# Attention kernel: maxima pieces spread over three PSUM banks and moved between the score products

## The chip, the cores and the metric

The kernel runs on one core of a Trainium2 chip. The metric is the device time of one execution in microseconds. Before the change the median of three runs is 873.17 us (872.11 to 873.54).

## The reference, cut to what matters

A decoder layer over 2048 positions of width 256: a recurrent mixing layer, cross-attention to 1601 context rows with 8 heads of 64, and a routed feed-forward layer. The change touches the attention alone:

```
q = (x @ Wq).reshape(b, n, HEADS, DIM_HEAD).transpose(0, 2, 1, 3)
k = (context @ Wk).reshape(b, m, HEADS, DIM_HEAD).transpose(0, 2, 1, 3)
v = (context @ Wv).reshape(b, m, HEADS, DIM_HEAD).transpose(0, 2, 1, 3)
scores = jnp.einsum('bhnd,bhmd->bhnm', q, k) * scale
attn = jax.nn.softmax(scores, axis=-1)
out = jnp.einsum('bhnm,bhmd->bhnd', attn, v)
return out.transpose(0, 2, 1, 3).reshape(b, n, HIDDEN) @ Wo + bo
```

## The kernel before

The attention is 16 steps, `S` = 0 to 15. A step is one chunk of 512 queries (`c = S // 4`) and one pair of heads (`p = S % 4`). The 1601 keys are 13 tiles, 12 of 128 keys and one of 65.

**Scores.** For each tile and each of the two heads, `score` multiplies K by Q into a bank of `st`. Each head uses 64 rows of TensorE's array, so a product of head 0 and one of head 1 run side by side; such a pair is called a slot here. K and Q are split into a high and a low part, which gives three products (`HIGH`, `LOW_QUERY`, `LOW_KEY`), and a fourth, `MAXIMA`, adds minus the row maximum. For the four tiles of `SEEDED` ScalarE copies the maximum into the bank instead, and the fourth product falls away. `st0` and `st1` take turns, so tile `t` may start when ScalarE has taken the exponential (`exp`, `a_probs`) of tile `t - 2`. GpSimd adds the results up (`accG`); `values` multiplies them by V into the bank `av`.

**Pieces.** The maxima of step `S + 1` are found during step `S`. A `piece` multiplies 128 queries of one head by 512 keys into a bank (`mx0` for head 0, `mx1` for head 1), and VectorE takes the maximum (`piece_maximum`, `v_mx`). There are 13 pieces per head, so 13 pairs and 26 pieces per step; one pair is short: it holds the last 66 columns, of four groups of queries. A piece may start when the piece two before it has been read.

**Order on TensorE in a step.** A transpose of the maxima (`max_transpose`, into `mx1`), the query projection of the next step (`q_proj`, into `misc`), then three runs. Run 0 is tiles 0 to 4, then `sums(S - 1)` into `misc` (the softmax's denominator) and the values of tiles 0 to 2. Run 1 is tiles 5 to 8, then the values of tiles 3 to 8. Run 2 is tiles 9 to 12, then the values of tiles 9 to 12. `PIECE_AT` puts one pair of pieces in each of tiles 1 to 12, so four pairs are in each run; the thirteenth (`LATE_PAIR`) stands between the values of tiles 9 and 10. In steps 4, 8 and 12 an output projection (`output`) follows in two halves. Step 15 has no pieces.

**Other queues.** VectorE does, in order, `max_rows` (writes `M`), `q_low`, the 26 maxima with four divisions (`divide`) among them at the places that `DIVIDE_AFTER` names, then `all_maxima`. ScalarE does `copy_av` of the step before, `q_high`, then the exponentials and seeds. Every queue is in the order written by hand. An instruction that waits holds all behind it on its engine.

Of the kernel before, what the change touches and what calls it, by code (L numbers as in the profile page):

```python
# [40 lines left out]
def before_attention(nc, io, mem):  # L41
# [5 lines left out]
    with ExitStack() as ctx:  # L47
# [337 lines left out]
        def tensor_part(pe):  # L385
# [113 lines left out]
RING = 8  # L499


def at_least(engine, semaphore, count):

    if count > 0:
        engine.wait_ge(semaphore, count)


def attention(nc, io, mem):
# [10 lines left out]
    Q_hi, Q_lo = mem["Q_hi"], mem["Q_lo"]  # L519
    x1T, mxp, nm = mem["x1T"], mem["mxp"], mem["nm"]  # L520
    with ExitStack() as ctx:
# [36 lines left out]
        a_av, p_sum, v_o = sem("a_av"), sem("p_sum"), sem("v_o")  # L558
# [140 lines left out]
        def vector_part(dve):  # L699
# [9 lines left out]

            def piece_maximum(F, n):  # L710
                i, j = piece_of(n)
                h, kn = (n - 1) % 2, MC[j][1]
                dve.wait_ge(p_mx, (F - 1) * PIECES + n)
                if i is None:
                    dve.tensor_reduce(mxp[:, F % 2, h * QT:(h + 1) * QT, j],  # L715
                                      mx[h][:, 0:QT * kn].rearrange("p (i n) -> p i n", i=QT), AX.X, ALU.max).then_inc(v_mx, 1)
                else:
                    dve.tensor_reduce(mxp[:, F % 2, h * QT + i, j:j + 1], mx[h][:, 0:kn], AX.X, ALU.max).then_inc(v_mx, 1)  # L718

            def all_maxima(F):  # L720
                dve.wait_ge(v_mx, F * PIECES)
# [31 lines left out]
            for S in range(STEPS):  # L753
                c, p = divmod(S, PAIRS)
# [39 lines left out]
        def tensor_part(pe):  # L794
# [57 lines left out]
            def tile(S, t, first_piece):  # L852

                parts = 3 if t in SEEDED else 4
# [4 lines left out]
                for slot in range(parts if first_piece is None else parts + 1):  # L859
# [35 lines left out]
            def output(c, half):  # L895

                if half == 0:
                    pe.wait_ge(d_wo, 16)
                    pe.wait_ge(v_o, (c + 1) * PAIRS * DIVS)
                else:  # L900
                    pe.wait_ge(v_mx, ((c + 1) * PAIRS + 1) * PIECES)
                bank = (misc, mx[0])[half]
                for i in (2 * half, 2 * half + 1):
                    for p in range(PAIRS):
                        mm = pe.matmul(bank[:, (i % 2) * D:(i % 2 + 1) * D], oT[:, p, i * P:(i + 1) * P], wo[:, p, :],  # L905
                                       start=(p == 0), stop=(p == PAIRS - 1))
                    mm.then_inc(p_wo, 1)
# [19 lines left out]
            for S in range(STEPS):  # L927
                c, p = divmod(S, PAIRS)
                ahead = S + 1 < STEPS
                if S > 0:  # L930
                    max_transpose(S)
                    if ahead:
                        q_proj(S + 1)
                n = 1
                for run, given in zip(RUNS, VALUES):
                    for t in run:
                        tile(S, t, n if ahead and t in PIECE_AT else None)
                        n += 2 if t in PIECE_AT else 0
                    if run is RUNS[0] and S > 0:
# [3 lines left out]
                    for t in given:
                        if t == LATE_PAIR and ahead:
                            piece(S + 1, n)
                            piece(S + 1, n + 1)
# [1036 lines left out]
```

## Time and profile before

| what | value |
|---|---|
| median of three runs | 873.17 us |
| the profiled execution: its own span | 871.8 us |
| TensorE busy | 846.5 us (97%) |
| VectorE busy | 572.2 us (66%) |
| GpSimd busy | 562.6 us (65%) |
| ScalarE busy | 422.9 us (49%) |
| attention, first to last transpose of the maxima | 101.67 to 598.60 us |
| one ordinary step (297.60 to 329.42) | 31.82 us |
| granted TensorE clock in it | 1.00 |

TensorE's busy share is modelled for overlapping matmuls, so it hides short gaps; the gaps are read from the starts of matmuls that follow each other. In these rows a matmul that was held by a wait starts with its weight load: the next one then follows 0.34 us later instead of 0.23. Starts are in microseconds from the span's start.

### The profile page before, as it was taken

Reading aid. Unit: us, or ns where it says so; the run is one execution under the profiler, and the core shown is the slowest. Engines: PE = TensorE matmul, PEld = TensorE weight load, DVE = VectorE, ACT = ScalarE, POOL = GpSimd, SP = SyncE. Lnnn points to the kernel's source line nnn. Section 1 sums busy time; section 2 is a strip of 40 time slices with the busy share of each in tenths; the row PEclk is TensorE's granted clock in tenths of the full one; section 3 lists DMA queues with packets and bytes.
Section 4 is the critical chain, followed back from the end, with each engine's and each line's share of the span. In section 5 each row is a group of like instructions: output and inputs, shape, how many; then the busy total and the mean of one; then the engine's idle time right before and its main releaser. Section 6 shows DMA issues by size and latency. Waiting matters only on the chain.

```text
span 871.8 us, 12762 instructions
## 1 busy us (share of the span) xinstructions
PE 846.5 (97%) x4670; PEld 497.9 (57%) x4670; DVE 572.2 (66%) x1149; ACT 422.9 (49%) x574; POOL 562.6 (65%) x366
## 2 busy tenths in 40 slices
PE   9998999999999999999999999999999999999994
PEld 4654545545556555555455456454478898885441
DVE  4798857667767677666677675775877845335553
ACT  3254456546545666453665563665555223323332
POOL 0354299898896898896988896989310063433444
PEclk9999999999999999999999999999999999999997
DMA  9213400100000300000110000103289111484420
GB/s 271 73 48 97 143 5 26 50 1 26 26 1 26 95 5 26 26 1 27 50 49 26 23 4 26 49 26 112 89 196 371 61 49 49 151 278 128 126 75 19
DMA packets 61309, 63.77 MB, mean 73 GB/s; under 512 B 4024, under 2 KB 51904, under 8 KB 61248
## 3 DMA queue, kind: packets, MB, share of 16 engines
q1 hardware_dynamic: 55008, 54.81, 20.1%
q0 software_dynamic: 2688, 6.31, 2.0%
q10 hardware_dynamic: 3552, 1.84, 0.7%
q8 instruction: 38, 0.62, 0.3%
q14 instruction: 23, 0.19, 0.1%
HBM read 44.83 MB, written 19.16 MB: 73 GB/s over the span
## 4 chain that ended last, share of the span: by engine, by line
PE 86%; DVE 9%; ACT 2%; issue 1%; POOL 1%; POOLq 0%; DVEq 0%
PE av L874 21%; PE st L847 19%; PE mx L832 9%; PE bg L1488 4%; PE bu L1488 4%; PE bt L1497 4%; PE bgu L1777 3%; ACT probs L665 2%; PE misc L813 2%; PE misc L891 2%; PE bank_a L399 2%; PE bank_a L424 2%; PE bgu L1774 1%; PE br L1497 1%; PE mx L905 1%
## 5 line engine op out<-in xcount | busy, mean ns | idle before, releaser
L643 POOL TENSOR_TENSOR accG<-accG,probs 128x1024 f32<-128x1024 f32 (+1 forms) x170 | 404.6, 2380 | 31.1 <-ACT probs L665 14.3
L665 ACT ACTIVATE probs<-st 128x1024 f32<-128x1024 f32 (+1 forms) x208 | 212.4, 1025 | 137.0 <-PE st L847 135.1
L718 DVE TENSOR_REDUCE mxp<-mx 128x1 f32<-128x512 f32 x360 | 233.0, 686 | 36.4 <-PE mx L832 30.6
L874 PE MATMUL av<-probs,V 128*64 128x512 f32 (+1 forms) x832 | 191.7, 598 | 0.0
L832 PE MATMUL mx<-K_hi,Q_hi 64*128 64x512 f32 (+1 forms) x480 | 156.7, 405 | 2.5 <-DVE mxp L718 0.6
L847 PE MATMUL st<-Q_hi,K_hi 64*128 64x512 f32 (+1 forms) x416 | 124.7, 436 | 1.3 <-ACT probs L665 1.3
L832 PEld LDWEIGHTS mx<-K_hi,Q_hi 64*128 64x128 f32 x480 | 72.0, 184 | 80.2 <-ACT probs L665 23.2
L874 PEld LDWEIGHTS av<-probs,V 128*64 128x64 f32 (+1 forms) x832 | 55.5, 136 | 105.7 <-issue 83.9
L847 PE MATMUL st<-Q_lo,K_hi 64*128 64x512 f32 (+1 forms) x416 | 113.0, 402 | 0.0
L847 PE MATMUL st<-Q_hi,K_lo 64*128 64x512 f32 (+1 forms) x416 | 97.4, 392 | 0.0
L733 DVE RECIPROCAL misc<-misc 128x128 f32<-128x128 f32 x64 | 61.4, 960 | 16.6 <-PE misc L891 16.6
L847 PE MATMUL st<-M,ones_r 64*128 64x512 f32 (+1 forms) x288 | 68.1, 393 | 0.0
L847 PEld LDWEIGHTS st<-Q_hi,K_hi 64*128 64x128 f32 (+1 forms) x416 | 50.8, 180 | 22.3 <-issue 11.4
L670 ACT ACTIVATE st<-seed 128x1024 f32<-128x1024 f32 x64 | 62.9, 1022 | 0.5 <-DMA seed<-scratch_maxima 0.5
L847 PEld LDWEIGHTS st<-Q_lo,K_hi 64*128 64x128 f32 (+1 forms) x416 | 58.9, 181 | 4.2
L643 POOL TENSOR_TENSOR accG<-probs 128x1024 f32<-128x1024 f32 x16 | 38.3, 2395 | 26.8 <-ACT probs L665 26.8
L847 PEld LDWEIGHTS st<-Q_hi,K_lo 64*128 64x128 f32 (+1 forms) x416 | 51.7, 181 | 4.4
L1175 POOL DMA_INDIRECT scratch_sorted_x<-x2s,pos x16 | 17.0, 1061 | 37.6 <-DVE pos L1332 23.7
L715 DVE TENSOR_REDUCE mxp<-mx 128x4 f32<-128x264 f32 x30 | 11.7, 432 | 44.0 <-PE mx L832 44.0
L1488 PE MATMUL bg<-x2T_high,wgate_cut 128*128 128x512 f32 x128 | 40.2, 395 | 0.3 <-DVE h_raw L1358 0.3
L1488 PE MATMUL bu<-x2T_high,wup_cut 128*128 128x512 f32 x128 | 40.0, 394 | 0.0
L675 ACT ACTIVATE o_raw<-av 128x512 f32<-128x512 f32 x16 | 9.6, 597 | 60.8 <-PE av L874 60.8
(260 smaller groups left out, 1346.1 us busy)
## 6 DMA issues: line engine op xcount, KB each, us to landing
seed<-scratch_maxima SPq DMA_DIRECT2D x16, 512.0 KB, 3.8
w_gate_up<-in_gate_up SPq DMA_DIRECT2D x4, 2048.0 KB, 12.4
w_down<-in_down SPq DMA_DIRECT2D x2, 2048.0 KB, 9.8
scratch_sorted_x<-zero SPq DMA_DIRECT2D x6, 514.0 KB, 8.2
xs<-scratch_sorted_x SPq DMA_DIRECT2D x24, 128.5 KB, 2.8
scratch_base<-zero SPq DMA_DIRECT2D x6, 512.0 KB, 8.9
base<-scratch_base SPq DMA_DIRECT2D x24, 128.0 KB, 2.0
xring<-in_x SPq DMA_DIRECT2D x4, 512.0 KB, 9.1
```

The lines of the kernel that those rows point to most:

```text
L399: mm = pe.matmul(banks[n % 2][:], w_in[:, k, e * P:(e + 1) * P], xT[:, k, c * 512:(c + 1) * 512], start=(k == 0), stop=(k == DK - 1))
L643: pool.tensor_tensor(total[0:r], so_far[0:r], probs[0:r, place(S, t)], ALU.add).then_inc(g_add, 1)
L665: act.activation(probs[0:r, place(S, t)], st[g % 2][0:r, :], ACT.Exp, scale=DH ** -0.5).then_inc(a_probs, 1)
L670: act.activation(st[(S * KT + t) % 2][:], seed[:], ACT.Copy).then_inc(a_seed, 1)
L718: dve.tensor_reduce(mxp[:, F % 2, h * QT + i, j:j + 1], mx[h][:, 0:kn], AX.X, ALU.max).then_inc(v_mx, 1)
L733: dve.reciprocal(misc[:, cols], misc[:, cols]).then_inc(v_rsum, 1)
L832: mm = pe.matmul(mx[h][:, a * kn:(a + 1) * kn], Q_hi[F % 2][rows, q * P:(q + 1) * P], K_hi[rows, F % PAIRS, k0:k0 + kn], start=True, stop= ...
L847: mm = pe.matmul(st[g % 2][0:r, h * QC:(h + 1) * QC], w, q, start=(part == 0 and t not in SEEDED), stop=(part == last), skip_group_check=t ...
L874: mm = pe.matmul(av[h * DH:(h + 1) * DH, :], V[0:r, t, (2 * p + h) * DH:(2 * p + h + 1) * DH], probs[0:r, place(S, t), h * QC:(h + 1) * QC ...
L1488: mm = pe.matmul(bank[f % 2][:], wp[:, k, f * P:(f + 1) * P], xp[:, k, cols], start=(k == n == 0), stop=(k == DK - 1 and n == len(products ...
L1497: return pe.matmul(sum_bank(c * QT + i)[:, 0:D], h, (wd_high, wd_low, wd_high)[n][:, f, :], start=(f == n == 0), stop=(f == FK - 1 and n = ...
L1777: pe.matmul(out[0:HALF, 0:cols], rows_T[:, k * P:k * P + HALF], chosen_rows, start=(k == 0), stop=(k == DK - 1))
```

## The change

The pieces no longer have a place per tile but per run: `PIECE_SLOTS` gives for each run and each head the slots that hold a piece. Run 0 gets five pairs, runs 1 and 2 four each, the values none. `PIECE_BANKS` names the bank of each piece: `mx0`, `mx1` and `av` in turn in run 0, `mx0` and `mx1` in run 1, `mx0`, `mx1` and `misc` in run 2. A piece waits until the last piece in its own bank has been read; the first one in a bank waits for what used the bank before. The first value product of a step therefore waits for the last maximum read from `av` (`LAST_IN_AV`, the ninth), and the first half of `output` for the last one read from `misc` (`LAST_IN_MISC`, the twenty-fourth). The wait for a score bank (`place_free`) stands just ahead of a tile's first product, no longer ahead of the piece that opened the tile. The short pair is the tenth (counted from 0: 9) instead of the ninth, and the four divisions come after maxima 10, 10, 16 and 18 instead of 8, 8, 16 and 16.

```diff
-PIECE_AT = {1: (0, 1), 2: (0, 2), 3: (0, 2), 4: (0, 2), 5: (0, 0), 6: (1, 3), 7: (1, 4), 8: (1, 4),
-            9: (0, 1), 10: (0, 1), 11: (0, 2), 12: (0, 2)}
-SHORT = 8
-LATE_PAIR = 10
+PIECE_SLOTS = (((3, 7, 11, 16, 24), (5, 9, 16, 19, 24)),
+               ((0, 7, 9, 15), (2, 4, 12, 17)),
+               ((3, 5, 11, 17), (4, 7, 12, 14)))
...
+SHORT = 9
...
-DIVIDE_AFTER = (8, 8, 16, 16)
+DIVIDE_AFTER = (10, 10, 16, 18)
...
                 if n == 1:
                     pe.wait_ge(a_hi, F)
-                    c, p = divmod(F - 1, PAIRS)
+                before = [k for k in range(1, n) if PIECE_BANK[k - 1] == bank]
+                if before:
+                    pe.wait_ge(v_mx, (F - 1) * PIECES + before[-1])
+                elif bank == "mx0":
                     if p == 1 and c > 0:
                         pe.wait_ge(v_r, c * QT)
-                if n <= 2:
-                    at_least(pe, v_mx, (F - 2) * PIECES + PIECES - 2 + n)
-                if n > 2:
-                    pe.wait_ge(v_mx, (F - 1) * PIECES + n - 2)
+                elif bank == "mx1":
+                    pe.wait_ge(v_mT, F)
+                elif bank == "av":
+                    at_least(pe, a_av, F - 1)
+                else:
+                    pe.wait_ge(v_lo, F)
+                    at_least(pe, v_o, (F - 1) * DIVS)
...
+                for slot in range(len(products) + len(slots[0])):
                     for h in range(2):
-                        if first_piece is None or slot < PIECE_AT[t][h]:
-                            score(S, t, slot, h)
-                        elif slot == PIECE_AT[t][h]:
-                            piece(S + 1, first_piece + h)
-                        else:
-                            score(S, t, slot - 1, h)
+                        if slot in slots[h]:
+                            piece(S + 1, n)
+                            n += 1
+                            continue
+                        t, part = products[given[h]]
+                        if part == HIGH and given[1 - h] <= given[h]:
+                            place_free(S, t)
+                        score(S, t, part, h)
+                        given[h] += 1
...
-                if t == 0:
-                    at_least(pe, a_av, S)
+                if t == 0 and S < STEPS - 1:
+                    pe.wait_ge(v_mx, S * PIECES + LAST_IN_AV)
+                elif t == 0:
+                    pe.wait_ge(a_av, S)
...
+                    pe.wait_ge(v_mx, (c + 1) * PAIRS * PIECES + LAST_IN_MISC)
                     pe.wait_ge(v_o, (c + 1) * PAIRS * DIVS)
```

On TensorE, the end of run 2 and the values after it, before. `K_hi,Q_hi` into `mx` is a piece, into `st` a product of scores; `probs,V` is a value product; 65 columns are the last tile.

```order
L847 MATMUL st0<-Q_hi0,K_lo 65x512 x2
L847 MATMUL st0<-M,ones_r 65x512 x2
L874 MATMUL av<-probs,V 64x512 [waits a_probs]
L874 MATMUL av<-probs,V 64x512
L832 MATMUL mx0<-K_hi,Q_hi1 128x512 [waits v_mx]
L832 MATMUL mx1<-K_hi,Q_hi1 128x512 [waits v_mx]
L874 MATMUL av<-probs,V 64x512 [waits a_probs]
```

The same place now:

```order
L877 MATMUL st0<-Q_hi0,K_lo 65x512
L862 MATMUL mx1<-K_hi,Q_hi1 128x512 [waits v_mx]
L877 MATMUL st0<-M,ones_r 65x512
L914 MATMUL av<-probs,V 64x512 [waits a_probs]
L914 MATMUL av<-probs,V 64x512
L914 MATMUL av<-probs,V 64x512 [waits a_probs]
```

The last pieces stand in the run, beside products, and the values follow each other.

On TensorE, the start of run 2 (tiles 9 and 10), before. The four products of 66 columns are one piece of the short pair.

```order
L832 MATMUL mx0<-K_hi,Q_hi1 128x66 [waits v_mx,a_seed]
L832 MATMUL mx0<-K_hi,Q_hi1 128x66 x3
L847 MATMUL st1<-Q_hi0,K_hi 128x512 x2
L832 MATMUL mx1<-K_hi,Q_hi1 128x66 [waits v_mx]
L832 MATMUL mx1<-K_hi,Q_hi1 128x66 x3
L847 MATMUL st1<-Q_lo0,K_hi 128x512 x2
L847 MATMUL st1<-Q_hi0,K_lo 128x512 x2
L832 MATMUL mx0<-K_hi,Q_hi1 128x512 [waits v_mx,a_seed]
```

The same place now:

```order
L877 MATMUL st1<-Q_hi0,K_hi 128x512 [waits a_seed]
L877 MATMUL st1<-Q_hi0,K_hi 128x512
L877 MATMUL st1<-Q_lo0,K_hi 128x512 x2
L877 MATMUL st1<-Q_hi0,K_lo 128x512 x2
L862 MATMUL mx0<-K_hi,Q_hi1 128x66 [waits v_mx]
L862 MATMUL mx0<-K_hi,Q_hi1 128x66 x3
L877 MATMUL st0<-Q_hi0,K_hi 128x512 [waits a_seed]
L877 MATMUL st0<-Q_hi0,K_hi 128x512
L862 MATMUL mx1<-K_hi,Q_hi1 128x66 [waits v_mx]
```

The three pairs of products of tile 9 come first and the short pair behind them; no piece of 512 columns is left inside tile 9.

On TensorE, the end of run 0 (tile 4), before:

```order
L832 MATMUL mx1<-K_hi,Q_hi1 128x512 [waits v_mx]
L847 MATMUL st0<-Q_hi0,K_lo 128x512 x2
L847 MATMUL st0<-M,ones_r 128x512 x2
L891 MATMUL misc<-accG1,ones 64x512 [waits v_lo,g_add]
L891 MATMUL misc<-accG1,ones 64x512
L874 MATMUL av<-probs,V 64x512 [waits a_av,a_probs]
```

The same place now:

```order
L877 MATMUL st0<-M,ones_r 128x512 x2
L862 MATMUL av<-K_hi,Q_hi1 128x512 [waits v_mx]
L862 MATMUL mx0<-K_hi,Q_hi1 128x512 [waits v_mx]
L931 MATMUL misc<-accG1,ones 64x512 [waits v_lo,g_add]
L931 MATMUL misc<-accG1,ones 64x512
L914 MATMUL av<-probs,V 64x512 [waits v_mx,a_probs]
```

A fifth pair, pieces nine and ten, closes the run, and the first value product waits for VectorE (`v_mx`) where it waited for ScalarE's copy (`a_av`).

## Rows read from the trace of the kernel before

**Rows 1.** The page: busy us, share of the span, instructions of each engine.
```profile
PE 846.5 (97%) x4670; PEld 497.9 (57%) x4670; DVE 572.2 (66%) x1149; ACT 422.9 (49%) x574; POOL 562.6 (65%) x366
```

**Rows 2.** The page: the chain that ended last, shares by engine.
```profile
PE 86%; DVE 9%; ACT 2%; issue 1%; POOL 1%; POOLq 0%; DVEq 0%
```

**Rows 3.** Windows: stretch and length, busy us of PE, PEld, DVE, ACT, POOL, clock.
```profile
101.67:131.18 29.51, 29.35 (x182) 15.27 (x183) 17.80 (x29) 17.68 (x18) 24.31 (x11) 1.00 0.18 54
131.18:163.01 31.83, 31.70 (x192) 16.32 (x191) 22.63 (x37) 18.22 (x19) 28.90 (x13) 1.00 0.06 18
297.60:329.42 31.82, 31.69 (x192) 16.27 (x190) 22.64 (x37) 18.24 (x19) 28.52 (x13) 1.00 0.12 35
```

**Rows 4.** Timeline of TensorE, run 0 of step 6: start, us, line, tiles, count.
```profile
299.58 0.50 PE L847 MATMUL st<-Q_hi,K_hi 64*128 64x512 f32 x2
299.92 0.39 PE L847 MATMUL st<-Q_lo,K_hi 64*128 64x512 f32 x2
300.15 0.40 PE L847 MATMUL st<-Q_hi,K_lo 64*128 64x512 f32 x2
...
301.54 0.40 PE L847 MATMUL st<-M,ones_r 64*128 64x512 f32 x2
301.93 0.50 PE L832 MATMUL mx<-K_hi,Q_hi 64*128 64x512 f32 x1
...
305.65 0.46 PE L847 MATMUL st<-M,ones_r 64*128 64x512 f32 x2
306.04 1.08 PE L891 MATMUL misc<-accG,ones 128*64 128x512 f32 x4
306.95 2.74 PE L874 MATMUL av<-probs,V 128*64 128x512 f32 x12
309.62 0.50 PE L832 MATMUL mx<-K_hi,Q_hi 64*128 64x512 f32 x2
```

**Rows 5.** Timeline of TensorE, late pair of step 5 and step 6's transpose.
```profile
293.43 1.08 PE L874 MATMUL av<-probs,V 128*64 128x512 f32 x4
294.44 0.50 PE L832 MATMUL mx<-K_hi,Q_hi 64*128 64x512 f32 x2
294.87 2.80 PE L874 MATMUL av<-probs,V 128*64 128x512 f32 x12
297.60 0.33 PE L800 MATMUL mx<-ident,nm 128*128 128x128 f32 x1
```

**Rows 6.** Timeline of TensorE, values after run 1, then run 2 of step 6.
```profile
314.63 5.37 PE L874 MATMUL av<-probs,V 128*64 128x512 f32 x24
319.93 0.30 PE L832 MATMUL mx<-K_hi,Q_hi 64*128 64x66 f32 x1
...
321.96 0.43 PE L847 MATMUL st<-Q_hi,K_lo 64*128 64x512 f32 x2
322.52 0.46 PE L832 MATMUL mx<-K_hi,Q_hi 64*128 64x512 f32 x1
...
325.25 1.08 PE L874 MATMUL av<-probs,V 128*64 128x512 f32 x4
```

**Rows 7.** Timeline of ScalarE in step 6; in brackets idle time before, and its releaser.
```profile
299.69 0.60 ACT L649 ACTIVATE Q_hi<-misc 128x512 fp32r<-128x512 f32 x1 [1.37 <-PE misc L813]
300.85 2.18 ACT L665 ACTIVATE probs<-st 128x1024 f32<-128x1024 f32 x2 [0.56 <-PE st L847]
...
304.81 1.03 ACT L665 ACTIVATE probs<-st 128x1024 f32<-128x1024 f32 x1 [0.35 <-PE st L847]
306.15 1.03 ACT L665 ACTIVATE probs<-st 128x1024 f32<-128x1024 f32 x1 [0.31 <-PE st L847]
...
321.41 2.05 ACT L665 ACTIVATE probs<-st 128x1024 f32<-128x1024 f32 x2 [3.81 <-PE st L847]
324.03 1.03 ACT L665 ACTIVATE probs<-st 128x1024 f32<-128x1024 f32 x1 [0.57 <-PE st L847]
```

**Rows 8.** Timeline of ScalarE in the short window 302 to 303.2.
```profile
302.01 1.03 ACT L665 ACTIVATE probs<-st 128x1024 f32<-128x1024 f32 x1
```

**Rows 9.** Timeline of VectorE in step 6.
```profile
300.32 0.69 DVE L708 TENSOR_TENSOR Q_lo<-misc,Q_hi 128x512 fp32r<-128x512 f32 x1 [1.66 <-ACT Q_hi L649]
...
309.37 0.29 DVE L735 TENSOR_TENSOR oT<-o_raw,misc 128x128 f32<-128x128 f32 x1
310.16 5.28 DVE L718 TENSOR_REDUCE mxp<-mx 128x1 f32<-128x512 f32 x8 [0.51 <-PE mx L832]
```

**Rows 10.** Timeline of VectorE in the short window 299.5 to 301.8.
```profile
301.04 1.29 DVE L718 TENSOR_REDUCE mxp<-mx 128x1 f32<-128x512 f32 x2
```

**Rows 11.** One tile's instructions, the maxima: duration ns min/median/max, first and last.
```profile
L718 DVE TENSOR_REDUCE mxp<-mx x360: 678/690/693, 103.6 to 596.6; 128x1 f32<-128x512 f32 x180
```

More of the change, by code:

```diff
@@ L489 @@
 VALUES = (range(0, 3), range(3, 9), range(9, KT))
-PIECE_AT = {1: (0, 1), 2: (0, 2), 3: (0, 2), 4: (0, 2), 5: (0, 0), 6: (1, 3), 7: (1, 4), 8: (1, 4),
-            9: (0, 1), 10: (0, 1), 11: (0, 2), 12: (0, 2)}
-SHORT = 8
-LATE_PAIR = 10
+PIECE_SLOTS = (((3, 7, 11, 16, 24), (5, 9, 16, 19, 24)),
+               ((0, 7, 9, 15), (2, 4, 12, 17)),
+               ((3, 5, 11, 17), (4, 7, 12, 14)))
+PIECE_BANKS = (("mx0", "mx1", "av", "mx0", "mx1", "av", "mx0", "mx1", "av", "mx0"),
+               ("mx0", "mx1", "mx0", "mx1", "mx0", "mx1", "mx0", "mx1"),
+               ("mx0", "mx1", "misc", "mx0", "mx1", "misc", "mx0", "mx1"))
+SHORT = 9
 SEEDED = (5, 6, 9, 10)
 SEEDS_AFTER = {4: (5, 6), 8: (9, 10)}
-DIVIDE_AFTER = (8, 8, 16, 16)
+DIVIDE_AFTER = (10, 10, 16, 18)
 SEEN = {3: 4, 5: 6, 7: 8, 9: 10, 11: 12}
@@ L499, with score_products, piece_heads @@
 RING = 8
+def score_products(run):
+    return [(t, part) for t in run for part in range(3 if t in SEEDED else 4)]
+def piece_heads():
+    order = []
+    for slots in PIECE_SLOTS:
+        order += [h for slot in range(max(max(row) for row in slots) + 1) for h in range(2) if slot in slots[h]]
+    return tuple(order)
+PIECE_HEAD = piece_heads()
+PIECE_BANK = sum(PIECE_BANKS, ())
+LAST_IN_AV = max(n for n in range(PIECES) if PIECE_BANK[n] == "av") + 1
+LAST_IN_MISC = max(n for n in range(PIECES) if PIECE_BANK[n] == "misc") + 1
 def at_least(engine, semaphore, count):
@@ L549, in attention @@
         mx = [ctx.enter_context(nc.psum_tensor(f"mx{i}", [P, QC], F32)) for i in range(2)]
+        piece_banks = {"mx0": mx[0], "mx1": mx[1], "av": av, "misc": misc}
         d_wo, d_x1Tc, d_x1c, d_x2 = sem("d_wo"), sem("d_x1Tc"), sem("d_x1c"), sem("d_x2")
@@ L572, in piece_of @@
         def piece_of(n):
-            k = (n - 1) // 2
+            k = PIECE_HEAD[:n - 1].count(PIECE_HEAD[n - 1])
             whole = len(MC) - 1
@@ L711, in piece_maximum @@
                 i, j = piece_of(n)
-                h, kn = (n - 1) % 2, MC[j][1]
+                h, kn, bank = PIECE_HEAD[n - 1], MC[j][1], piece_banks[PIECE_BANK[n - 1]]
                 dve.wait_ge(p_mx, (F - 1) * PIECES + n)
@@ L715, in piece_maximum @@
                     dve.tensor_reduce(mxp[:, F % 2, h * QT:(h + 1) * QT, j],
-                                      mx[h][:, 0:QT * kn].rearrange("p (i n) -> p i n", i=QT), AX.X, ALU.max).then_inc(v_mx, 1)
+                                      bank[:, 0:QT * kn].rearrange("p (i n) -> p i n", i=QT), AX.X, ALU.max).then_inc(v_mx, 1)
                 else:
-                    dve.tensor_reduce(mxp[:, F % 2, h * QT + i, j:j + 1], mx[h][:, 0:kn], AX.X, ALU.max).then_inc(v_mx, 1)
+                    dve.tensor_reduce(mxp[:, F % 2, h * QT + i, j:j + 1], bank[:, 0:kn], AX.X, ALU.max).then_inc(v_mx, 1)
             def all_maxima(F):
@@ L819, in piece @@
                 i, j = piece_of(n)
-                h, (k0, kn) = (n - 1) % 2, MC[j]
+                h, (k0, kn), bank = PIECE_HEAD[n - 1], MC[j], PIECE_BANK[n - 1]
                 rows = slice(DH * h, DH * h + DH)
+                c, p = divmod(F - 1, PAIRS)
                 if n == 1:
                     pe.wait_ge(a_hi, F)
-                    c, p = divmod(F - 1, PAIRS)
+                before = [k for k in range(1, n) if PIECE_BANK[k - 1] == bank]
+                if before:
+                    pe.wait_ge(v_mx, (F - 1) * PIECES + before[-1])
+                elif bank == "mx0":
                     if p == 1 and c > 0:
                         pe.wait_ge(v_r, c * QT)
-                if n <= 2:
-                    at_least(pe, v_mx, (F - 2) * PIECES + PIECES - 2 + n)
-                if n > 2:
-                    pe.wait_ge(v_mx, (F - 1) * PIECES + n - 2)
+                elif bank == "mx1":
[5 more added lines that the diff above has]
+                    at_least(pe, v_o, (F - 1) * DIVS)
                 for a, q in enumerate(range(QT) if i is None else (i,)):
-                    mm = pe.matmul(mx[h][:, a * kn:(a + 1) * kn], Q_hi[F % 2][rows, q * P:(q + 1) * P],
+                    mm = pe.matmul(piece_banks[bank][:, a * kn:(a + 1) * kn], Q_hi[F % 2][rows, q * P:(q + 1) * P],
                                    K_hi[rows, F % PAIRS, k0:k0 + kn], start=True, stop=True)
@@ L850, in score, with place_free @@
                     mm.then_inc(p_qk, 1)
-            def tile(S, t, first_piece):
-                parts = 3 if t in SEEDED else 4
+            def place_free(S, t):
                 if t in SEEDED:
@@ L858, in tile, with scores @@
                     at_least(pe, a_probs, S * KT + t - 1)
-                for slot in range(parts if first_piece is None else parts + 1):
-                    for h in range(2):
-                        if first_piece is None or slot < PIECE_AT[t][h]:
-                            score(S, t, slot, h)
-                        elif slot == PIECE_AT[t][h]:
-                            piece(S + 1, first_piece + h)
-                        else:
-                            score(S, t, slot - 1, h)
+            def scores(S, r, first_piece):
+                products = score_products(RUNS[r])
+                slots = PIECE_SLOTS[r] if first_piece is not None else ((), ())
+                given, n = [0, 0], first_piece
+                for slot in range(len(products) + len(slots[0])):
+                    for h in range(2):
+                        if slot in slots[h]:
[7 more added lines that the diff above has]
+                        given[h] += 1
             def values(S, t):
@@ L934, in tensor_part @@
                 n = 1
[L935 to L939, printed above, removed]
+                for r in range(len(RUNS)):
+                    scores(S, r, n if ahead else None)
+                    n += len(PIECE_BANKS[r])
+                    if r == 0 and S > 0:
                         sums(S - 1)
-                    if run is RUNS[-1] and p == 0 and c > 0:
+                    if r == len(RUNS) - 1 and p == 0 and c > 0:
                         output(c - 1, 0)
[L943 to L946, printed above, removed]
+                    for t in VALUES[r]:
                         values(S, t)
```

## The prediction

> **What bounds the kernel now.** I read the page first: TensorE is busy for 97% of the span, the next engine for 66% [rows 1], and the chain that ended last runs through TensorE for 86% [rows 2]. The attention's steps are therefore TensorE's order with its gaps. The windows show the size: an ordinary step takes 31.82 us, VectorE works for 22.6 of it, ScalarE for 18.2, GpSimd for 28.5 [rows 3]. Then I read the starts in TensorE's timeline. Where nothing holds it, a slot follows the last after 0.23 us (299.92 to 300.15). After a hold the first slot takes 0.34 (299.58 to 299.92): the weights are loaded only then, 0.11 more [rows 4]. Run 0 has 24 slots, which is 5.52 us at 0.23, but lasts from 299.58 to 306.04, which is 6.46. Run 2 has 17 whole slots, 3.91, and a short pair, and lasts 5.32 (319.93 to 325.25) [rows 6]. So holds and refills cost about 0.9 us in a run.
>
> What holds it is the loop of two score banks. A tile's last pair started at 301.54 and its exponential at 302.01, which is 0.46 later; the exponential takes 1.03; and the held matmul at 301.93 follows the end of the exponential before it, 300.85 + 1.03 = 301.88, by 0.05 [rows 4, 7, 8]. Adding the refill, a tile starts 0.46 + 1.03 + 0.05 + 0.11 = 1.65 us after the last pair of the tile two before it, or later. One tile and its pair of pieces are five slots, 1.15, between them. That is why exponentials stand 1.34 apart (304.81, 306.15) though one takes 1.03 [rows 7].
>
> **The change part by part**, for an ordinary step.
>
> *The late pair leaves the values.* From 293.43 to 297.60 TensorE does four tiles of values and the pair, 4.17 us [rows 5]. Six tiles without a pair take 319.93 - 314.63 = 5.30 [rows 6]; three take 309.62 - 306.95 = 2.67 [rows 4], so one more is (5.30 - 2.67) / 3 = 0.88 and four are 2.67 + 0.88 = 3.55. The difference is the pair itself and two switches between half-array and whole-array matmuls. Value: -0.62.
>
> *Run 0 gets this pair.* I walk its slots with zero at 299.69, when its first product streams. Slot 3, now a piece, needs Q_hi, which ends at 300.29 [rows 7]: 0.60 + 0.16 = 0.76 instead of 0.69. Tile 0 ends with slot 4 at 0.99, its exponential runs 1.45 to 2.48, and tile 2 at slot 10 is held from 2.37 to 2.64. Tile 1 ends at 2.14, exponential 2.60 to 3.63, so one head starts tile 3 at 3.79, the other is one slot behind and loses nothing more. Tile 2 ends at 3.56, exponential 4.02 to 5.05, tile 4 goes from 4.94 to 5.21. The fifth slot from there starts at 5.21 + 4 x 0.23 = 6.13, and the sums follow the start of the last pair by 0.39 (305.65 to 306.04 [rows 4]): 6.52; before, they start at 306.04 - 299.69 = 6.35. Value: +0.15, though a slot costs 0.23: in the order before, three tile boundaries in a row pay a hold and a refill.
>
> The banks do not hold there: VectorE is free at 1.32, after Q_lo (301.01), and takes one maximum per 0.61 (two in 1.29, one is 0.69) [rows 9 to 11]. By that the seventh ends at about 5.75 and the tenth piece needs its bank at 6.13.
>
> *Values wait for the ninth maximum.* This wait is not in the trace. The ninth piece starts at 6.13, its maximum starts 0.43 later (a piece that starts at 309.62, and so streams from 309.73, has its maximum at 310.16 [rows 4, 9]) and ends 0.69 after that, at 7.25; the sums cover TensorE until 6.52 + 0.91 (306.04 to 306.95) = 7.43. Behind this wait stand all the values, run 1 and with it ScalarE. From below it costs nothing, from above a maximum more, 0.61. I take 0.05, since the walk ends within 0.2 of the cover.
>
> *Run 1* keeps 18 slots and two banks. Its first piece is free at once, its third needs the first maximum: 0.43 + 0.69 + 0.16 = 1.28 after the start where its slot comes at 0.92; before, the third piece came at the sixth slot and waited for the same maximum. VectorE's two divisions start some 0.3 us later, but their end at about 10.3 on the walk's clock (before, 309.66 or 9.97 [rows 9]) lies ahead of the first maximum of run 1, at 10.6. Then the exponential of tile 5 holds tile 7, as before. I take 0, with 0.3 to either side.
>
> *Run 2.* Before, the short pair stands ahead of and between tile 9's products, and the first exponential starts at 321.41, 1.37 after the run's first stream at 320.04; tile 11 has to wait for its end, 322.43, and begins at 322.52, 0.56 after the pair before it [rows 6, 7]. Now tile 9's three pairs come first: the last at 0.46, exponential 0.92 to 1.95. The short pair (four loads of 0.11 per head) and tile 10 fill the time to 2.1, so tile 11 starts at 2.11, held by almost nothing. Tile 10 ends at 1.8, exponential 2.26 to 3.29, tile 12 starts at 3.45 instead of 3.26, its fifth slot starts at 4.37, and the values come 0.39 later, at 4.76. Before it is 325.25 - 320.04 = 5.21. Value: -0.45, the least certain term; its bounds are -0.65 (no hold left at tile 12) and 0.
>
> *Other places.* Pieces in `misc` wait for the divisions, which end during the values of run 1, and for Q_lo: nothing. The output in steps 4, 8 and 12 waits for the twenty-fourth maximum, whose piece stands in tile 11; the maximum ends about when the run does: 0 to 0.3, in three steps. GpSimd's additions need 28.5 us of a step [rows 3], so a step of 31 still covers them; this cover is gone if a step fell under 29. No DMA moves by itself, and step 15 has no pieces.
>
> *Sum.* -0.62 + 0.15 + 0.05 + 0 - 0.45 = -0.87 us a step, for steps 1 to 14: -12.2. Step 0 has no sums in run 0 to cover the ninth maximum: its value wait costs some 0.85 (7.35 against 6.52), so it gains under 0.1. For the outputs I add 0.1 in all. Total -12.2: the profiled span of 871.8 would be 859.6. The median stands 1.4 above that span, so 873.17 - 12.2 = 861.0.
>
> **Rivals.**
>
> *Holds only move (866.9).* The slots of run 2 are filled, yet exponentials keep their distance of 1.34 and the gain of 0.45 is lost at tiles 11 and 12. For it: every third and later exponential of a run stands that far apart now [rows 7]. Against it: the first one comes 0.45 earlier by plain order. Then -0.42 a step, 15 steps: -6.3.
>
> *VectorE becomes the bound of run 0 (877).* Ten maxima instead of eight must follow each other there, and the values wait for the ninth. It has 0.2 us of cover. If maxima came 0.76 apart instead of 0.61, the ninth would be 9 x 0.15 = 1.35 late; 1.2 of that shows, against a gain of 0.92 before the wait: +0.28 a step, +4 us. It decides from about 0.73 apart. Against it: over 360 maxima the duration stays within 678 to 693 ns [rows 11]. The Trainium skill, TensorEngine Tiling (Array Packing), section PSUM Bottleneck, says that tiled matmuls speed up TensorE and not the emptying of PSUM, which may then become the limit; by that rule this rival is the outcome. The trace agrees only in part: VectorE has idle time in every step [rows 3].
>
> *More than summed (856.8).* The refill of 0.11 is paid at fewer places, because score products that wait no longer stand behind a waiting piece: 0.3 a step more, -4.2.
>
> That the change does not do what it says is excluded by the order: no piece is left among the values, and the short pair stands behind tile 9.
>
> **How the numbers follow.** Sum as walked 0.63, holds only move 0.18, more than summed 0.12, VectorE bound or another loss of that size 0.07. The likeliest gives 861.0. The range goes from 856.5, the better case, to 867.5, just past the first rival; outside lie the last case and the edges of the others. About 0.2%, 1.75 us, is what a measurement of this kernel can tell from no change. Faster by more than that 0.89, within it 0.04, slower 0.07.
>
> **What would show it.** Ordinary steps of 30.95 us; no piece between values, and four tiles of values in about 3.55; run 0 about 6.5 from first to sums, run 1 unchanged at 5.0, run 2 near 4.8; the first exponential of run 2 about 0.9 after the run's start; the first value product straight behind the sums. Wrong would be a gap ahead of that value product, exponentials of run 2 still ending at 5.3, or a GpSimd that never idles.

## The result, and the profile after

| | before | after |
|---|---|---|
| median | 873.10 us (872.11 to 873.54) | 858.55 us (858.27 to 858.61) |
| ratio | 1 | 0.9832 [0.9818, 0.9846] |
| profiled execution, its span | 871.8 us | 856.7 us |
| first to last transpose of the maxima | 496.93 us | 482.58 us |

The change makes the kernel 14.55 us faster. The attention gives 14.35 of that. The first transpose also comes 0.64 us earlier in this trace, but the change touches nothing ahead of it. Over all the traces of this study it lies anywhere from 100.1 to 101.7 us. One of the six executions of slots_a, a kernel of the table further down, took 2098.79 us in the slow state; its median there is that of the other five (852.61 with it).

The page after, which answers to [rows 1, 2]; the last line is VectorE's maxima out of `mx0` and `mx1` (count, busy us, mean ns, idle before):

```profile
PE 833.5 (97%) x4670; PEld 498.6 (58%) x4670; DVE 562.6 (66%) x1149; ACT 423.0 (49%) x574; POOL 562.2 (66%) x366
...
PE 89%; DVE 7%; issue 1%; ACT 1%; POOL 1%; POOLq 0%; DVEq 0%
...
L741 DVE TENSOR_REDUCE mxp<-mx 128x1 f32<-128x512 f32 x285 | 186.0, 684 | 9.6 <-PE mx L862 8.6
```

The shares have hardly moved, and TensorE still sets the end. A page cannot show what happened here; the windows do (columns as in [rows 3]; steps 0, 1 and 6):

```profile
101.03:130.17 29.14, 28.29 (x182) 15.69 (x182) 17.34 (x29) 17.69 (x18) 23.74 (x10) 1.00 0.17 55
130.17:160.97 30.80, 30.80 (x192) 16.32 (x190) 21.98 (x37) 18.26 (x19) 28.51 (x12) 1.00 0.06 18
291.55:322.37 30.82, 30.82 (x192) 16.25 (x190) 21.99 (x37) 18.25 (x19) 28.51 (x12) 1.00 0.12 35
```

An ordinary step falls from 31.82 to 30.82 us, step 0 from 29.51 to 29.14, and the granted clock is 1.00 in both. 14 times about 1.0 and 0.37 make up the attention's 14.35.

TensorE's timeline of step 6 after, from its first score product to the next transpose (columns as in [rows 4]):

```profile
293.53 0.50 PE L877 MATMUL st<-Q_hi,K_hi 64*128 64x512 f32 x2
...
296.13 0.50 PE L877 MATMUL st<-Q_hi,K_hi 64*128 64x512 f32 x2
...
299.71 0.39 PE L862 MATMUL mx<-K_hi,Q_hi 64*128 64x512 f32 x1
299.72 0.38 PE L862 MATMUL av<-K_hi,Q_hi 64*128 64x512 f32 x1
300.03 1.08 PE L931 MATMUL misc<-accG,ones 128*64 128x512 f32 x4
300.97 2.80 PE L914 MATMUL av<-probs,V 128*64 128x512 f32 x12
303.70 0.49 PE L862 MATMUL mx<-K_hi,Q_hi 64*128 64x512 f32 x1
...
308.72 5.37 PE L914 MATMUL av<-probs,V 128*64 128x512 f32 x24
314.02 0.50 PE L877 MATMUL st<-Q_hi,K_hi 64*128 64x512 f32 x2
...
318.46 0.40 PE L862 MATMUL mx<-K_hi,Q_hi 64*128 64x512 f32 x1
318.78 3.66 PE L914 MATMUL av<-probs,V 128*64 128x512 f32 x16
322.37 0.33 PE L823 MATMUL mx<-ident,nm 128*128 128x128 f32 x1
```

Differences of starts give each part's length. Run 0 is 300.03 - 293.53 = 6.50, run 2 is 318.78 - 314.02 = 4.76, and the last values, now in one piece, are 322.37 - 318.78 = 3.59. Worked out in the same way for step 6 of every kernel of this study (us; the means over steps 1 to 3, 7, 10, 11 and 14, which do the same work, lie within 0.03 of these):

| kernel | run 0 | sums, values 0-2 | run 1 | run 2 | values 9-12 | median | ratio to before |
|---|---|---|---|---|---|---|---|
| before | 6.46 | 3.58 | 5.00 | 5.32 | 4.17 | 873.10 | |
| after | 6.50 | 3.67 | 5.02 | 4.76 | 3.59 | 858.55 | 0.9832 [0.9818, 0.9846] |
| two_banks | 7.51 | 3.59 | 5.03 | 5.64 | 3.59 | 884.85 | 1.0136 [1.0119, 1.0153] |
| no_av | 7.50 | 3.59 | 5.00 | 4.75 | 3.59 | 872.05 | 0.9992 [0.9982, 1.0002] |
| no_misc | 6.53 | 3.67 | 5.01 | 5.64 | 3.59 | 872.27 | 0.9991 [0.9982, 1.0001] |
| wait_early | 6.76 | 3.58 | 5.30 | 5.04 | 3.59 | 869.09 | 0.9957 [0.9940, 0.9973] |
| run2_old | 6.51 | 3.67 | 5.00 | 5.06 | 3.59 | 863.08 | 0.9888 [0.9872, 0.9905] |
| late_only | 7.77 | 3.58 | 5.02 | 5.33 | 3.59 | 883.89 | 1.0134 [1.0117, 1.0151] |
| short_behind | 6.45 | 3.59 | 5.01 | 6.03 | 4.17 | 883.26 | 1.0120 [1.0103, 1.0137] |
| one_more_maximum | 6.95 | 3.66 | 5.02 | 4.75 | 3.59 | 865.53 | 0.9918 [0.9902, 0.9935] |
| step0_misc | 6.52 | 3.66 | 5.03 | 4.75 | 3.59 | 857.78 | 0.9826 [0.9814, 0.9839] |
| slots_a | 6.25 | 3.59 | 4.98 | 4.73 | 3.59 | 852.40 | 0.9764 [0.9752, 0.9777] |
| slots_b | 6.29 | 3.59 | 4.98 | 4.75 | 3.59 | 853.61 | 0.9777 [0.9764, 0.9789] |

In the row of after, the gain sits in two places, run 2 (-0.56) and the last values (-0.58). Run 0 takes a pair more for 0.04 us, where a free slot costs 0.23.

### The profile page after: what moved, and what is told of

Same layout as the page of the kernel before. It is cut to its first block, busy times and chain, and to the rows that moved or that the text cites. A ratio compares the mean times of both kernels' runs of the same rounds, so it can differ in the third digit from the quotient of the medians.

```text
span 856.7 us, 12643 instructions
## 1 busy us (share of the span) xinstructions
PE 833.5 (97%) x4670; PEld 498.6 (58%) x4670; DVE 562.6 (66%) x1149; ACT 423.0 (49%) x574; POOL 562.2 (66%) x366
## 4 chain that ended last, share of the span: by engine, by line
PE 89%; DVE 7%; issue 1%; ACT 1%; POOL 1%; POOLq 0%; DVEq 0%
PE st L877 22%; PE av L914 22%; PE mx L862 6%; PE bg L1525 5%; PE bu L1525 4%; PE bt L1534 4%; PE bgu L1814 3%; PE misc L836 3%; PE misc L931 2%; PE bank_a L399 2%; PE bank_a L424 2%; PE bgu L1811 1%; PE br L1534 1%; PE misc L946 1%; PE mx L946 1%; PE by L1814 1%
## 5 line engine op out<-in xcount | busy, mean ns | idle before, releaser
L741 DVE TENSOR_REDUCE mxp<-mx 128x1 f32<-128x512 f32 x285 | 186.0, 684 | 9.6 <-PE mx L862 8.6
L862 PE MATMUL mx<-K_hi,Q_hi 64*128 64x512 f32 (+1 forms) x405 | 131.5, 367 | 0.0
L877 PE MATMUL st<-Q_hi,K_hi 64*128 64x512 f32 (+1 forms) x416 | 117.0, 453 | 1.3 <-ACT probs L688 1.3
L877 PE MATMUL st<-Q_hi,K_lo 64*128 64x512 f32 (+1 forms) x416 | 108.3, 392 | 0.0
L862 PEld LDWEIGHTS mx<-K_hi,Q_hi 64*128 64x128 f32 x405 | 66.4, 185 | 27.1 <-issue 12.2
L877 PE MATMUL st<-M,ones_r 64*128 64x512 f32 (+1 forms) x288 | 81.0, 396 | 0.0
L877 PEld LDWEIGHTS st<-Q_hi,K_hi 64*128 64x128 f32 (+1 forms) x416 | 47.9, 180 | 51.5 <-ACT probs L688 24.2
L877 PEld LDWEIGHTS st<-Q_hi,K_lo 64*128 64x128 f32 (+1 forms) x416 | 57.2, 181 | 6.8
L877 PEld LDWEIGHTS st<-Q_lo,K_hi 64*128 64x128 f32 (+1 forms) x416 | 54.1, 181 | 2.8
L877 PEld LDWEIGHTS st<-M,ones_r 64*128 64x128 f32 (+1 forms) x288 | 43.4, 179 | 6.3 <-DVE M L726 0.5
```

Source lines behind the costliest of these rows:

```text
L741: dve.tensor_reduce(mxp[:, F % 2, h * QT + i, j:j + 1], bank[:, 0:kn], AX.X, ALU.max).then_inc(v_mx, 1)
L862: mm = pe.matmul(piece_banks[bank][:, a * kn:(a + 1) * kn], Q_hi[F % 2][rows, q * P:(q + 1) * P], K_hi[rows, F % PAIRS, k0:k0 + kn], start ...
```

## The experiments

Two theories stand against each other. **Theory A** takes the prediction's sum at its word, which has no price for the third bank: the gain is the order's (the pair out of the values, tile 9's products ahead of the short pair), and the banks hold nothing. **Theory B**: the order alone loses time, because a piece that waits for its bank holds the score products behind it on TensorE. The third bank, and the place of the score wait, are what let the order pay.

**two_banks.** The change, with all pieces in two banks and the old wait ahead of the values; the wait of `output` for the twenty-fourth maximum, which only `misc` needs, goes too (not shown):

```diff
-PIECE_BANKS = (("mx0", "mx1", "av", ...), ("mx0", "mx1", ...), ("mx0", "mx1", "misc", ...))
+PIECE_BANKS = (("mx0", "mx1") * 5, ("mx0", "mx1") * 4, ("mx0", "mx1") * 4)
-                if t == 0 and S < STEPS - 1:
-                    pe.wait_ge(v_mx, S * PIECES + LAST_IN_AV)
-                elif t == 0:
-                    pe.wait_ge(a_av, S)
+                if t == 0:
+                    at_least(pe, a_av, S)
```

> The changed kernel with its slots as they are, but all pieces alternate between mx0 and mx1, and the first value product waits for ScalarE's copy again. Theory A, the prediction's sum: the gain is in the order (no pair among the values, the short pair behind tile 9), banks do not hold; then at most 0.2 us a step is lost, 858.5 to 861.5. Theory B, the third bank is what lets the order pay: a piece held until the one two before it has been read holds all of TensorE behind it; with the first maximum at 1.35 us of run 0 and 0.61 each the tenth piece can start only at about 7 us where its slot is at 6.1, and in run 2 the shorts' maxima hold tile 10: 1.5 to 2 us a step, 881 to 889, slower than the kernel before the change.

It is slower than the kernel before: run 0 takes 7.51 and run 2 5.64. With the values at 3.59 as in after, the order alone does not give the gain, and Theory A falls.

**no_av and no_misc.** The third bank is taken from one run at a time: only the first row of `PIECE_BANKS` becomes `("mx0", "mx1") * 5` (and the old wait ahead of the values returns), or only the last becomes `("mx0", "mx1") * 4` (and the wait of `output` goes).

> The changed kernel, only run 0 falls back to two banks (mx0 and mx1 in turn, the values wait for ScalarE's copy as before the change); run 2 keeps misc as its third. Theory A: 0 to 0.1 us a step better or worse, 857 to 860. Theory B: run 0 longer by about 1 us, 871 to 875, and runs 1 and 2 as in the changed kernel (5.0 and 4.76 us).

> The changed kernel, only run 2 falls back to two banks; run 0 keeps av. Theory A: run 2 stays at 4.76 us, 858 to 860. Theory B: run 2 goes up by 0.6 to 0.9 us and so to or above the 5.32 of the kernel before, though the short pair still stands behind tile 9's products: 867 to 872.

Either one brings the kernel back to the time of before. The bank costs 7.50 - 6.50 = 1.00 us a step in run 0 and 5.64 - 4.76 = 0.88 in run 2, and no other stage moves except the values after run 0, by 0.08. The median of no_misc is a little above the range that B had given. VectorE's timeline of no_av in run 0 shows what happens:

```profile
299.41 0.69 DVE L730 TENSOR_TENSOR Q_lo<-misc,Q_hi 128x512 fp32r<-128x512 f32 x1 [1.66 <-ACT Q_hi L671]
300.02 3.24 DVE L740 TENSOR_REDUCE mxp<-mx 128x1 f32<-128x512 f32 x5
303.73 1.98 DVE L740 TENSOR_REDUCE mxp<-mx 128x1 f32<-128x512 f32 x3 [0.47 <-PE mx L861]
305.97 1.29 DVE L740 TENSOR_REDUCE mxp<-mx 128x1 f32<-128x512 f32 x2 [0.27 <-PE mx L861]
```

and of after, in the same place:

```profile
294.27 0.69 DVE L731 TENSOR_TENSOR Q_lo<-misc,Q_hi 128x512 fp32r<-128x512 f32 x1 [1.66 <-ACT Q_hi L672]
294.88 1.28 DVE L741 TENSOR_REDUCE mxp<-mx 128x1 f32<-128x512 f32 x2
296.07 0.68 DVE L741 TENSOR_REDUCE mxp<-av 128x1 f32<-128x512 f32 x1
296.67 1.28 DVE L741 TENSOR_REDUCE mxp<-mx 128x1 f32<-128x512 f32 x2
298.06 0.69 DVE L741 TENSOR_REDUCE mxp<-av 128x1 f32<-128x512 f32 x1
298.67 1.28 DVE L741 TENSOR_REDUCE mxp<-mx 128x1 f32<-128x512 f32 x2
300.14 0.69 DVE L741 TENSOR_REDUCE mxp<-av 128x1 f32<-128x512 f32 x1 [0.19 <-PE av L862]
300.75 0.68 DVE L741 TENSOR_REDUCE mxp<-mx 128x1 f32<-128x512 f32 x1
```

With two banks TensorE waits for VectorE's first maxima (the third piece starts at 300.75, just behind the first maximum's end, 300.02 + 0.69 = 300.71). The products behind it slip, and then VectorE waits (0.47, 0.27) for pieces that stand behind those products. In one queue the holds add up. With three banks a piece is nearly always there when VectorE comes free: it idles for 298.06 - 297.95 = 0.11 us ahead of the sixth maximum and 0.19 ahead of the ninth. By the Trainium skill (TensorEngine Tiling (Array Packing), section PSUM Bottleneck), emptying PSUM can become the limit of tiled matmuls. The run with two banks agrees only in part: TensorE waits for the maxima, but VectorE, which takes them, idles for 0.47 and 0.27 us in the same run 0.

In run 2 of no_misc TensorE's first whole piece behind the short pair names VectorE's maximum of that pair:

```profile
289.06 0.49 PE L861 MATMUL mx<-K_hi,Q_hi 64*128 64x66 f32 x3
289.74 0.49 PE L861 MATMUL mx<-K_hi,Q_hi 64*128 64x512 f32 x1 [0.18 <-DVE mxp L737]
```

**late_only and short_behind.** From the other side: the kernel before with one move of the change each, and two banks. In late_only the late pair goes to tile 0 (`PIECE_AT[0] = (3, 4)`, `LATE_PAIR = None`, `SHORT = 9`, `DIVIDE_AFTER = (10, 10, 18, 18)`). In short_behind the short pair goes behind tile 9's products:

```diff
-            9: (0, 1), 10: (0, 1), 11: (0, 2), 12: (0, 2)}
+            9: (3, 3), 10: (0, 1), 11: (0, 2), 12: (0, 2)}
```

> The kernel before, only the late pair leaves the values: it opens run 0, at the end of tile 0 (slots 3 and 4), the short pair and the divisions are renumbered to stay where they are, the banks stay two. Theory A, the prediction's first two terms: -0.58 for the values, up to +0.23 for a slot in run 0, so -0.35 a step, 866 to 869. Theory B: the third piece now comes two slots after the first and waits for a maximum that VectorE cannot begin before Q_lo is done, so run 0 grows by 1 us or more: 880 to 890, slower than before.

> The kernel before, only the short pair moves behind tile 9's three pairs of products (slot 3 for both heads); two banks, the wait ahead of the piece. Theory A, the prediction's term for run 2: -0.45 us a step, 865 to 868. Theory B: the next piece, which opens tile 10, waits for the short maxima in its own bank and holds the products behind it: 0.5 to 0.8 us a step more, 879 to 885, although the first exponential of run 2 comes 0.45 us earlier.

Both are slower than the kernel before, by 11 and 10 us. late_only gets the 0.58 of the values and pays 7.77 - 6.46 = 1.31 in run 0. short_behind pays 0.71 in run 2. TensorE's timelines show where: in late_only the third piece,

```profile
303.53 0.39 PE L832 MATMUL mx<-K_hi,Q_hi 64*128 64x512 f32 x1
...
304.61 0.47 PE L832 MATMUL mx<-K_hi,Q_hi 64*128 64x512 f32 x1 [0.69 <-DVE mxp L718]
```

and in short_behind the first whole piece behind the short pair:

```profile
291.70 0.64 PE L832 MATMUL mx<-K_hi,Q_hi 64*128 64x66 f32 x8
292.84 0.46 PE L832 MATMUL mx<-K_hi,Q_hi 64*128 64x512 f32 x1 [0.51 <-DVE mxp L715]
```

Both brackets name VectorE's maximum: the piece waits for its bank, and the products behind it wait with it. So each of the two moves, which gain 14.55 us together with the third bank and the new place of the score wait, loses time without them. late_only has its pair at the end of tile 0, not where the change has it. Whether some other order with two banks could gain was not tried, nor was the third bank of run 0 with the old order.

**wait_early.** The wait for the score bank goes back ahead of the pieces that stand directly before a tile's first product:

```diff
                         if part == HIGH and given[1 - h] <= given[h]:
-                            place_free(S, t)
+                            at = len(todo)
+                            while at and todo[at - 1][0] is piece:
+                                at -= 1
+                            todo.insert(at, (place_free, S, t))
```

> The changed kernel, only the wait for a score bank stands ahead of the piece or pieces that come directly before a tile's first product, as before the change. Theory A: it costs a refill of 0.11 at up to three tiles a step, 862 to 864. Theory B: a piece that could fill the hold is held itself, so each such tile loses its slot of 0.23 on top: 0.6 to 0.8 a step, 867 to 871.

It costs 10.54 us: 0.26, 0.28 and 0.28 in the three runs. Each is a slot of 0.23 and a little more: the piece that could have filled the hold stands behind it. Tile 2 of step 6 shows it, in wait_early

```profile
299.83 0.39 PE L877 MATMUL st<-M,ones_r 64*128 64x512 f32 x1
300.17 0.49 PE L862 MATMUL mx<-K_hi,Q_hi 64*128 64x512 f32 x1
300.18 0.72 PE L877 MATMUL st<-Q_hi,K_hi 64*128 64x512 f32 x2
```

and in after:

```profile
295.56 0.61 PE L877 MATMUL st<-M,ones_r 64*128 64x512 f32 x2
295.79 0.39 PE L862 MATMUL mx<-K_hi,Q_hi 64*128 64x512 f32 x1
296.13 0.50 PE L877 MATMUL st<-Q_hi,K_hi 64*128 64x512 f32 x2
```

Tile 2's first product comes 2.60 or 2.61 us after the start of the run in both (296.13 - 293.53; 300.18 - 297.57). In after the piece has already gone by then.

**run2_old.** The change, with run 2's pieces about where the kernel before had them:

```diff
-               ((3, 5, 11, 17), (4, 7, 12, 14)))
+               ((0, 4, 8, 13), (1, 5, 10, 15)))
```

> The changed kernel with three banks, only the pieces of run 2 stand in the slots they had before the change (head 0: 0, 4, 8, 13; head 1: 1, 5, 10, 15; the short pair opens the run). Theory A, the prediction's: the order of run 2 is worth what run 2 lost, 0.56 us a step, so 866 to 868. Theory B, the third bank and the place of the wait carry most of it: only the shorts' 0.2 to 0.3 us come back, 861 to 863.

Run 2 takes 5.06 instead of 4.76. The order which the prediction made responsible for run 2 is worth 0.30 us a step, with the third bank in place; the rest of the 0.56, 5.32 - 5.06 = 0.26, is the bank's and the wait's. The median is at the upper end of what B had given.

**one_more_maximum.** To measure VectorE's slack in run 0, the second piece's maximum is taken twice (0.61 us more work, back to back):

```diff
+                if n == 2:
+                    dve.tensor_reduce(twice[:, 0:1], bank[:, 0:kn], AX.X, ALU.max)
```

> The changed kernel with one maximum more in run 0 of each step: VectorE takes the second piece's maximum twice (0.61 us of added work, result unused). It prices the rival in which VectorE becomes the bound of run 0. If VectorE has the cover that the walk gave it (0.2 us at the ninth maximum and gaps of 0.1 to 0.2 in front of pieces 6, 7 and 9): 0.2 to 0.4 us a step, 861 to 865. If VectorE's chain already is the bound, all of it shows: 0.6 a step, 867 to 868. If VectorE is far from it: 858.5 to 859.

Run 0 grows by 6.95 - 6.50 = 0.45 us, a little more than expected; so the slack is 0.61 - 0.45 = 0.16 us. VectorE was nearly the bound of run 0.

**step0_misc.** Step 0 has no sums, and `misc` is free in its run 0. There the third bank is `misc`, and the values needn't wait:

```diff
+            bank = PIECE_BANK[n - 1]
+            return "misc" if F == 1 and bank == "av" else bank
...
-                if t == 0 and S < STEPS - 1:
+                if t == 0 and 0 < S < STEPS - 1:
```

> The changed kernel; only in step 0, where no sums stand between run 0 and the values, misc takes the place of av as the third bank of run 0 (misc is free there once Q_lo is read), so that the first value product does not wait for the ninth maximum. If that wait is what makes step 0's run 0 last 7.50 us to the values instead of 6.75: step 0 is 0.7 to 1.0 us shorter, 857.5 to 857.9. If step 0 is set by something else: 858.5.

Its window of step 0, beside that of after above:

```profile
101.57:129.85 28.28, 28.28 (x181) 15.82 (x181) 17.33 (x29) 17.69 (x18) 23.24 (x10) 1.00 0.18 57
```

Step 0 falls by 29.14 - 28.28 = 0.86 us, and its run 0 from 7.50 to 6.56. After's TensorE there:

```profile
107.49 0.39 PE L862 MATMUL av<-K_hi,Q_hi 64*128 64x512 f32 x1
107.51 0.39 PE L862 MATMUL mx<-K_hi,Q_hi 64*128 64x512 f32 x1
108.76 0.65 PE L914 MATMUL av<-probs,V 128*64 128x512 f32 x2 [0.85 <-ACT probs L688]
```

and VectorE's:

```profile
107.92 0.69 DVE L741 TENSOR_REDUCE mxp<-av 128x1 f32<-128x512 f32 x1 [0.18 <-PE mx L862]
```

This is a bracket to distrust. The value product names ScalarE, but follows the end of the ninth maximum, 107.92 + 0.69 = 108.61, and taking that wait away takes the 0.85 away.

**slots_a and slots_b.** Both build on step0_misc and place the pieces by the holds just measured: the first two of run 0 in slots 5 and 4 instead of 3 and 5, since VectorE comes free only after `Q_lo`, the later ones of the two heads mostly in different slots, and the short pair as the eleventh. slots_b is a second such table.

```diff
-PIECE_SLOTS = (((3, 7, 11, 16, 24), (5, 9, 16, 19, 24)),
-               ((0, 7, 9, 15), (2, 4, 12, 17)),
-               ((3, 5, 11, 17), (4, 7, 12, 14)))
+PIECE_SLOTS = (((5, 8, 13, 19, 24), (4, 9, 14, 17, 23)),
+               ((1, 7, 9, 16), (0, 5, 11, 17)),
+               ((1, 4, 8, 12), (0, 6, 8, 13)))
-SHORT = 9
+SHORT = 10
-DIVIDE_AFTER = (10, 10, 16, 18)
+DIVIDE_AFTER = (10, 10, 17, 18)
```

> Step 0 as in step0_misc, and other slots with the same three banks: run 0 (5, 8, 13, 19, 24) and (4, 9, 14, 17, 23), run 1 (1, 7, 9, 16) and (0, 5, 11, 17), run 2 (1, 4, 8, 12) and (0, 6, 8, 13), the short pair is the eleventh, divisions after 10, 10, 17, 18. If what is left in the changed kernel are holds of pieces on their banks and of tiles on the two score banks, which a piece placed directly ahead of a tile's first product fills and a piece placed two slots later does not cause: 0.4 to 0.6 us a step less, 850 to 853. If the exponentials set the runs, whatever the slots: 857 to 859.

> The same question with another table, in which the heads' pieces stand apart: run 0 (6, 8, 10, 18, 24) and (4, 12, 14, 19, 22), run 1 (2, 7, 9, 14) and (0, 4, 11, 17), run 2 (2, 6, 8, 13) and (0, 4, 8, 12), the short pair is the eleventh. If holds on banks are what is left: 850 to 853, as slots_a. If pieces of the two heads that drift apart cost TensorE something that the walk does not have: clearly more than slots_a.

slots_a beats both kernels: 852.40 us. Run 0 takes 6.25, 0.25 less than in after, and the values follow the sums unheld, 0.08 less. slots_b, at 853.61 us, lies a little above the range given for it and 1.2 us above slots_a; what sets the two apart was not looked into. The window of step 6:

```profile
288.25:318.66 30.41, 30.41 (x191) 16.89 (x189) 21.98 (x37) 18.26 (x19) 28.54 (x13) 1.00 0.12 36
```

and the end of VectorE's run 0 in it:

```profile
295.30 1.28 DVE L742 TENSOR_REDUCE mxp<-mx 128x1 f32<-128x512 f32 x2
296.50 0.68 DVE L742 TENSOR_REDUCE mxp<-av 128x1 f32<-128x512 f32 x1
297.10 0.68 DVE L742 TENSOR_REDUCE mxp<-mx 128x1 f32<-128x512 f32 x1
```

The ninth maximum follows the eighth without a gap and ends at 297.18, ahead of the sums' end. VectorE now works through the whole of run 0. If that holds for other tables too, a shorter run 0 would need fewer maxima in it; this was not tried.

## Why the prediction was right, and where it was wrong

Direction, stages and bounds held: 858.55 lies in the range, 2.45 us under the 861.0. Each step in turn:

- **Late pair out of the values, -0.62.** Measured -0.58 (4.17 to 3.59). It had been priced with 0.88 a tile; four tiles take 3.59, not 3.55. As a free slot costs 0.23, the two changes between half-array and whole-array matmuls cost 0.35. The Trainium skill (TensorEngine Tiling (Array Packing), section Key Properties) says that a change of tiling mode drains TensorE; the 0.35 fits that, though no run here parts a drain from other costs of the change.
- **Run 0, +0.15.** Measured +0.04; the working itself gives 6.52 - 6.35 = 0.17. The walk was right in form: tile 2 was to start at 2.64 and starts at 296.13 + 0.11 - 293.64 = 2.60. The mis-sized step is "the sums follow the start of the last pair by 0.39": it is 0.31 here (299.72 to 300.03) and 0.32 at the end of run 2 (318.46 to 318.78). The row it came from reads 0.46 for a group of two whose single matmul takes 0.39 [rows 4], so its second matmul began 0.07 after the first: 0.39 contained a drift between the heads. Starts of groups must be taken from their last member. Twice 0.07 in 14 steps is 2.0 of the 2.45 us. The walk's tile starts, up to 0.06 late in run 0 and 0.04 in run 2, give 1.4 more; the terms of the values and of run 1, each a little too good, take 1.4 back, and step 0 adds 0.3. So errors of both signs stand in the sum, and that it came out this near is in part luck.
- **Values wait for the ninth maximum, +0.05.** Measured +0.09: the first value product comes 0.94 after the sums instead of 0.91, and the held start adds 0.05 or 0.06 to the values. The ninth maximum ends at 300.83, which is 7.19 on the walk's clock, where 7.25 was worked out. The cover of 0.18 was not there, though. The sums take TensorE until 300.03 + 0.91 = 300.94, 0.11 after the maximum's end, and the held value product of step 0 starts 108.76 - 108.61 = 0.15 after its maximum. For the third piece of run 1 the walk adds 0.16 behind the maximum, for the value product nothing; with it, 0.02 of the 0.18 would have been left.
- **Run 1, 0.** Measured +0.02.
- **Run 2, -0.45.** Measured -0.56, and 0.07 of the difference is again the 0.39. The size was near; the cause was wrong, and this is the step of the reasoning that failed. The prediction took the gain for plain order: tile 9's products first, hence the first exponential at 0.92. ScalarE's timeline after shows just that (315.05 - 314.13 = 0.92), and the exponentials still 1.2 to 1.3 apart:

```profile
315.05 1.03 ACT L688 ACTIVATE probs<-st 128x1024 f32<-128x1024 f32 x1 [3.41 <-PE st L877]
316.39 1.03 ACT L688 ACTIVATE probs<-st 128x1024 f32<-128x1024 f32 x1 [0.31 <-PE st L877]
317.61 1.03 ACT L688 ACTIVATE probs<-st 128x1024 f32<-128x1024 f32 x1 [0.19 <-PE st L877]
318.92 1.02 ACT L688 ACTIVATE probs<-st 65x1024 f32<-65x1024 f32 x1 [0.29 <-PE st L877]
```

  But with two banks the short pair in its new place costs 0.71 (short_behind), and the whole new order of run 2 costs 5.64 - 5.32 = 0.32 (no_misc). The order is worth 0.30, the third bank 0.88 and the place of the score wait 0.28, and each was measured with the others in place, so they don't add up to 0.56. The walk had let pieces start whenever their slot came, which is true only with the third bank, and so its size came out near; but that bank had no price of its own, in run 0 either, where it is worth 1.00.
- **Step 0, under -0.1.** Measured -0.37. The wait was to cost 0.85; taking it away gives 0.86. It was the rest of its run 0 that was priced too high: without the wait it takes 6.56, less than the 6.75 of before, not more.
- **Outputs, +0.1 in all.** Measured 0. In steps 4, 8 and 12 the first output product follows the start of run 2 by 4.75 to 4.77 us, as the values do elsewhere, and what comes behind it takes as long as before, apart from the late pair's 0.58. These steps fall by 0.96 to 1.00 us, and steps 5, 9 and 13 by 0.94 to 0.96, since their run 0 grows by 0.05 to 0.11.

Of the rivals, **holds only move** (866.9) is out, since run 2 gained all that was forecast. **VectorE as the bound of run 0** (877) did not come, because maxima follow each other every 0.60 us and not every 0.73, but only 0.16 us of slack were left, and the wait for the ninth maximum shows with 0.09 already. **More than summed** (856.8) lies nearer to the result than the forecast, 1.75 against 2.45 us, but most of the gain beyond the sum came from the 0.39, which has nothing to do with refills.

## What to carry to other kernels

Where one in-order queue waits for two different engines (here a score bank for ScalarE, a piece's bank for VectorE), count the buffers of each wait before judging an order: with two banks this order was some 12 us slower than the kernel before, with three 14.55 us faster. Put each wait at the first instruction that needs it, not at the head of a block. And when a walk is made from starts in a trace, take the distance from the last matmul of a group, and price a new buffer by what happens without it.

## What the hardware showed that was not expected

- A bank more gave 0.88 to 1.00 us in a run though VectorE was busy only 22 of 32 us of a step. Its idle time over a step did not show its slack in run 0, which was 0.16 us.
- Two engines held each other by turns: VectorE waited for TensorE (0.47 and 0.27 us in no_av) in the same run in which TensorE waited for VectorE.
- The costs of the missing banks in the two runs nearly add up: 13.5 (no_av) and 13.7 us (no_misc) over the time after the change, 26.3 for both (two_banks).
